# Wavelet gate, 1x1 convolution and layer norm: piece distance, order of ln, last-row loads, 1/sigma and last relu moved

## What was changed

Upper pieces run 10 steps ahead of the lower ones instead of 12. ScalarE does ln of an image behind both H copies of its step instead of between them. The last 6 rows of x come in eight loads, each for 16 images and all 6 rows, one per four images from image 16 on, instead of six loads, each for one row of all images, at images 10 to 15. At the hand-over ScalarE copies each tail unit's W result between square and ln of one of the last two images. In the output stage ScalarE starts ln and exp of the variances after the first instead of the second tile of the pair, VectorE reads the variances at the end of tile 1 instead of inside tile 2, and its refinement moves with it. The last 14 tiles get bias and relu on ScalarE instead of VectorE.

```diff
--- before.py
+++ after.py
@@ -36,7 +36,7 @@
 TP = TROWS * TIMG
 TGROUP = 64
 NTAIL = NIMG // TGROUP
-LAGS = 12
+LAGS = 10
 K_GATE = 0.1
 LN_EPS = 1e-5
 GATE_ONE = 1.0 + 1e-8 / K_GATE ** 2
@@ -349,9 +349,10 @@
                 sp.dma_start(m_dram[:, 0, :], zero_row[:]).then_inc(pads_out, 16)
                 sp.dma_start(m_dram[:, MPAD - 1, :], zero_row[:]).then_inc(pads_out, 16)
 
-            def load_tail(r):
-
-                sp.dma_start(x_last[r * TIMG:(r + 1) * TIMG], x_tail[:, :, H - TROWS + r, :]).then_inc(tail_in, 16)
+            def load_tail(g):
+
+                sp.dma_start(x_last[:, bass.ds(g, 1), :], x_tail[:, bass.ds(g, 1), H - TROWS:, :].rearrange(
+                    "i g r w -> r i (g w)")).then_inc(tail_in, 16)
 
             def store_m(i, u):
 
@@ -378,9 +379,11 @@
                 if i == 2 * XB + 1:
                     sp.wait_ge(ready, WREADY)
                     sp.dma_start(tail_band[:], c_bands[0:TP, nb + ns:]).then_inc(tail_in, 16)
-                if i > 2 * XB + 1:
-                    load_tail(i - 2 * XB - 2)
-            with sp.Fori(4, NIMG // XB) as p:
+            with sp.Fori(4, 4 + NIMG // TIMG) as p:
+                for k in range(XB):
+                    image(p, k)
+                load_tail(p - 4)
+            with sp.Fori(4 + NIMG // TIMG, NIMG // XB) as p:
                 for k in range(XB):
                     image(p, k)
 
@@ -617,7 +620,7 @@
                                                 start=(k == 0), stop=(k == 3), skip_group_check=True)
                     last.then_inc(w_done, 1)
 
-            pe.wait_ge(tail_in, 16 * (TROWS + 1))
+            pe.wait_ge(tail_in, 16 * (NIMG // TIMG + 1))
             for i in range(NTAIL):
                 h_tail(i)
             for i in range(NTAIL):
@@ -796,11 +799,10 @@
                     squares(*ago(i4, s, 2))
                 if after:
                     copy_h(*ahead, 1)
-                if two:
-                    log(*ago(i4, s, 2))
                 if after:
                     copy_h(*ahead, 3)
                 if two:
+                    log(*ago(i4, s, 2))
                     exp(*ago(i4, s, 2))
                 copy_sd(i4, s, 0)
 
@@ -818,13 +820,13 @@
             for i in range(NTAIL):
                 for q in (1, 3):
                     copy_h(last + 1, i, q, TGROUP // TIMG * TP)
-            for s in range(XB - 2, XB):
-                squares(last, s)
-                log(last, s)
-                exp(last, s)
             for i in range(NTAIL):
+                squares(last, XB - 2 + i)
                 for blk in range(2):
                     copy_sd(last + 1, i, blk)
+                log(last, XB - 2 + i)
+                exp(last, XB - 2 + i)
+            for i in range(NTAIL):
                 squares(last + 1, i)
                 log(last + 1, i)
                 exp(last + 1, i)
@@ -863,8 +865,8 @@
                             square_y(p, t)
                         elif not first:
                             square_y(p - 1, 2 * TPS + t)
-                    if k % TPS == 2 and not (first and k == 2):
-                        first_rsqrt(2 * p + k // TPS - 1, 1 - k // TPS, first)
+                        if t % TPS == 0 and not (first and t == 0):
+                            first_rsqrt(2 * p + t // TPS - 1, 1 - t // TPS, first)
                     if not (last and k == tiles - 2):
                         copy_q(p, k + 2)
 
@@ -878,6 +880,10 @@
             square_y(TRIPS, TPS - 2)
             square_y(TRIPS, TPS - 1)
             first_rsqrt(STEPS - 1, 0, False)
+            for k in range(TPS - LAG, TPS):
+                act.wait_ge(norm_done, 2 * TPS * TRIPS + k + 1)
+                nc.scalar.activation(z_tile(k), z_tile(k), ACT.Relu, bias=lnb_col[:]
+                                     ).then_inc(relu_done[k % TPS // RG], 16)
 
 
         @block.vector
@@ -1070,26 +1076,25 @@
                     if k % 2 == 0 and not (last and k == tiles - 2):
                         copy_q(p, k + 2)
                     if stats and at == 2:
-                        read_variance(n, 1 - u, first)
+                        newton(n, 0)
+                        newton(n, 1)
                     if stats and at == 4:
                         split_r(n, 1 - u, 0)
+                        split_r(n, 1 - u, 1)
                     if k >= LAG:
                         normalise(p, k - LAG)
                     elif not first:
                         normalise(p - 1, k - LAG + 2 * TPS)
-                    if stats and at == 2:
-                        newton(n, 0)
-                        newton(n, 1)
-                    if stats and at == 3:
-                        newton(n, 2)
-                    if stats and at == 4:
-                        split_r(n, 1 - u, 1)
                     if at == 1 and not last:
                         row_weights_of(p + u, 1 - u, first and u == 0)
                     if k >= LAG:
                         relu(p, k - LAG)
                     elif not first:
                         relu(p - 1, k - LAG + 2 * TPS)
+                    if stats and at == 1:
+                        read_variance(n, 1 - u, first)
+                    if stats and at == 3:
+                        newton(n, 2)
 
             row_weights_of(0, 0, first=True)
             copy_q(0, 0)
@@ -1105,7 +1110,6 @@
                 split_r(STEPS - 1, 0, part)
             for k in range(TPS - LAG, TPS):
                 normalise(TRIPS, k)
-                relu(TRIPS, k)
 
 
 # ---- launch: one core; inputs and outputs as the reference has them ----
```

## What the kernel has to compute

```python
def _dwt_last(x):                     # one db4 step along the last axis, symmetric padding
    xe = jnp.pad(x, [(0, 0)] * (x.ndim - 1) + [(7, 7)], mode='symmetric')[..., 1:]
    y = lax.conv_general_dilated(xe.reshape(-1, 1, L), [lo, hi], window_strides=(2,), padding='VALID')
    return y[..., 0, :], y[..., 1, :]
B, C, H, W = x.shape                  # 2, 64, 512, 512, float32
aW, dW = _dwt_last(x)
_, u_LH = _dwt_axis(aW, -2)
u_HL, _ = _dwt_axis(dW, -2)
gm = jnp.sqrt(u_LH ** 2 + u_HL ** 2 + 1e-08)
g = 1.0 / (1.0 + gm ** 2 / 0.1 ** 2)
up = lambda t: jax.image.resize(t, (B, C, H, W), method='linear')
u_k = x + up(g * u_LH) + up(g * u_HL)
y = jnp.einsum('bchw,oc->bohw', u_k, conv_w) + conv_b[None, :, None, None]
t = jnp.moveaxis(y, 1, -1)
mu = jnp.mean(t, axis=-1, keepdims=True)
var = jnp.mean((t - mu) ** 2, axis=-1, keepdims=True)
t = (t - mu) / jnp.sqrt(var + 1e-5) * ln_w + ln_b
return jnp.moveaxis(jax.nn.relu(t), -1, 1)
```

## Where the time went without the edit

| what | value |
|---|---|
| median of 3 runs (lowest, highest) | 1953.88 us (1953.27, 1964.02) |
| profiled execution, own time | 1960.61 us |
| its span | 1958.9 us |
| TensorE busy | 1763.1 us (90%) |
| VectorE, ScalarE, GpSimd busy | 1373.8, 1391.2, 583.6 us |
| 120 to 660 us: TensorE, ScalarE, VectorE busy; DMA share | 478.54, 460.44, 437.80 of 540 us; 0.82 |
| 760 to 1880 us: TensorE, ScalarE, VectorE busy; DMA share | 1077.58, 788.10, 790.51 of 1120 us; 0.93 |
| 690 to 740 us (hand-over): clock granted to TensorE | 0.50 to 0.77 |
| 80 to 100 us and 100 to 120 us: DMA share, GB/s | 1.11, 206 and 1.09, 226 |

### Profiler output for the unedited kernel

How to read it: one execution, slowest core, us unless ns; L and a number is a source line. 1 busy time by engine, 2 the same in 40 slices (tenths; PEclk the granted TensorE clock), 3 DMA queues, 4 the chain that set the end, 5 groups by cost and what they waited for, 6 DMA issues and landing times.

```text
span 1958.9 us, 131540 instructions
## 1 busy us (share of the span) xinstructions
PE 1763.1 (90%) x53696; PEld 1330.7 (68%) x53696; DVE 1373.8 (70%) x2804; ACT 1391.2 (71%) x2341; POOL 583.6 (30%) x1054
## 2 busy tenths in 40 slices
PE   6778888888888868999999999999999999999993
PEld 6778888888888866566666666666666666666661
DVE  2668888888888832677776777777777677677775
ACT  3668888888888836667677667767767767777671
POOL 0000000000000000445544544544544554454455
PEclk8899999999999968999999999999999999999996
DMA  5898888888888847899999999999999999999974
GB/s 185 195 239 262 264 268 262 260 264 262 268 262 262 260 118 177 262 292 293 288 286 295 289 286 289 297 285 290 289 294 281 296 289 284 287 293 289 295 226 121
DMA packets 285566, 514.44 MB, mean 263 GB/s; under 512 B 36568, under 2 KB 200792, under 8 KB 285528
## 3 DMA queue, kind: packets, MB, share of 16 engines
q1 hardware_dynamic: 235320, 377.40, 64.7%
q0 software_dynamic: 50208, 136.52, 21.3%
HBM read 343.11 MB, written 170.66 MB: 262 GB/s over the span
## 4 chain that ended last, share of the span: by engine, by line
PE 35%; DMA 23%; issue 20%; DVE 14%; ACT 3%; POOL 2%; POOLq 1%; DVEq 1%; SPq 0%; ACTq 0%
DMA out_dram<-z 20%; PE banks L512 14%; PE banks L523 6%; PE banks L641 4%; PE banks L662 3%; PE banks L687 3%; DVE z L1062 3%; DVE z L1008 3%; PE banks L672 3%; DVE z L912 2%; DMA y<-in_x_dram 2%; PE banks L705 2%; DVE resid L919 2%; POOL out_dram L462 2%; ACT x_rows L749 2%
## 5 line engine op out<-in xcount | busy, mean ns | idle before, releaser
L462 POOL DMA_DIRECT2D out_dram<-z x1038 | 577.4, 557 | 634.2 <-DVE z L1008 345.5
L512 PE MATMUL banks<-bands,y 64*64 64x70 f32 x16384 | 524.9, 224 | 98.5 <-ACT x_rows L749 44.7
L512 PEld LDWEIGHTS banks<-bands,y 64*64 64x64 f32 x16384 | 490.5, 135 | 124.7 <-issue 118.3
L523 PE MATMUL banks<-sums,x_rows 64*64 64x70 f32 x16384 | 529.5, 224 | 4.3 <-issue 4.3
L1062 DVE TENSOR_TENSOR z<-banks,y 128x512 f32<-128x512 f32 x520 | 357.4, 687 | 244.5 <-ACT y L846 107.3
L523 PEld LDWEIGHTS banks<-sums,x_rows 64*64 64x64 f32 x16384 | 488.1, 135 | 7.0 <-issue 6.9
L846 ACT ACTIVATE y<-banks,b_scaled,lnw_col 128x512 f32<-128x512 f32 x520 | 409.8, 788 | 0.0
L836 ACT COPY q_sb<-banks 128x384 f32<-128x384 f32 x260 | 124.6, 479 | 354.6 <-PE banks L641 354.6
L672 PEld LDWEIGHTS banks<-up_w,q_sb 64*64 64x64 f32 x10400 | 267.9, 133 | 144.6 <-issue 144.6
L842 ACT ACTIVATE y_sq<-banks,b_cent 128x512 f32<-128x512 f32 x520 | 361.3, 695 | 1.4 <-PE banks L672 0.6
L641 PE MATMUL banks<-w_rows,m_rows 128*64 128x128 f32 x5200 | 343.5, 279 | 13.7 <-DVE w_rows L1001 13.7
(11 more groups left out here) (39 smaller groups left out, 1242.8 us busy)
## 6 DMA issues: line engine op xcount, KB each, us to landing
x_rows<-in_x_dram SPq DMA_DIRECT2D x526, 256.0 KB, 5.9
out_dram<-z POOLq DMA_DIRECT2D x1038, 128.0 KB, 5.6
y<-in_x_dram SPq DMA_DIRECT2D x256, 512.0 KB, 4.6
m_rows<-m_scratch SPq DMA_DIRECT2D x260, 259.0 KB, 4.5
m_scratch<-m_out SPq DMA_DIRECT2D x128, 259.0 KB, 4.2
sums<-in_bands_dram SPq DMA_DIRECT2D x1, 536.0 KB, 9.0
x_rows<-in_spread_dram SPq DMA_DIRECT2D x1, 512.0 KB
m_scratch<-m_out POOLq DMA_DIRECT2D x12, 32.4 KB, 4.1
```

The source lines that it names most:

```text
L462: pool.dma_start(out[b, :, bass.ds(low + g, 1), :].rearrange("c h w -> c (h w)"), z[g * C:(g + 1) * C, u if r >= 0 else 1 - u, t, :]).then ...
L512: last = nc.tensor.matmul(h_bank(q)[HB * c:HB * c + HB, :, HB * k + at:HB * k + at + n], x_in[rows, s, k, P * q + HB * c:P * q + HB * c + HB],
L523: last = nc.tensor.matmul(w_bank(v)[HB * c:HB * c + HB, :, HB * (k // 2) + at:HB * (k // 2) + at + QW], hfilt[rows, s % 2, q, 1 - f, P * b ...
```

## Measured

The edit saved 5.2% of the run time.

| what | before | after |
|---|---|---|
| median of the runs timed together | 1954.61 us | 1856.95 us (1848.81 to 1860.11, 4 runs) |
| ratio to before, 95% interval | 1 | 0.9484 (0.9441 to 0.9528) |
| span of the profiled execution | 1958.9 us | 1858.4 us |
| first matmul of the tail units (end of the filter stage) | 696.28 us | 632.62 us |
| first matmul of the output stage | 736.37 us | 673.83 us |

The kernel is 5.2% faster, by about 98 us, which is more than the range given. In the spans the filter stage gives 63.7 us, the hand-over takes 1.1 us more (41.2 for 40.1 us), the output stage gives 38.0 us. The profiled execution was the longest of the four of the kernel after (1860.11 us), so differences between traces are some us apart from those between medians.

What follows compares the result with a forecast made beforehand. The prediction took TensorE to bound both long stages. Filter stage -33, early loads -7, output stage -28, hand-over about -4 and end -1 summed to -73 us, 1881, shaded to 1889 us, range 1862 to 1928.

Steps and rivals of the forecast that it cites:

- the term of -33 us: Filter stage: four fifths of TensorE's 0.39 us copy wait per image over 128 images, 39 us, less 6 us.
- 6 us for lower pieces that wait for their upper ones: Filter stage: a loss of 6 us, as lower pieces now wait for their upper ones, set against 39 us gained.
- the strongest way to the other side: Filter stage, lag ten: eight groups per image each wait 0.1 us, 100 us in all, about 1985 us; slower side 0.06.
- Both mechanisms named for it: Filter stage: ln behind both copies frees the second copy of a wait and 0.73 us; smaller lag frees banks sooner.
- 0.28 us per image: Filter stage: two steps less between upper and lower pieces free each bank about 0.28 us sooner.
- -7 us: Early filter stage, 20 to 120 us: spreading last-row loads over 32 images removes about half of TensorE's 15.8 us x wait.
- the second term: Early filter stage: the gain from spreading the loads of last rows over 32 images, sized at 7 us.
- -28 us: Output stage: VectorE's earlier bank read removes a 0.64 us wait per step, 41 us in all, less 0.2 us per step.
- a loss of 0.2: Output stage: ScalarE's ln and exp before the second tile's two passes lose an estimated 0.2 us per step.
- -4 us: Hand-over: about 4 us saved, since the second tail filter no longer waits behind two images' ln and exp.
- 1 us was forecast for the end: End of the kernel, paced by GpSimd's issues: 1 us saved.
- The shade of 8 us: Whole kernel: the forecast was moved from the terms' sum of 1881 us to 1889 us.

## Afterwards

### Why the prediction was right on the side and too small in size

The kernel became 98 us faster (ratio 0.9484, 0.9441 to 0.9528), where 65 us had been forecast and 26 to 92 us had been allowed. The main cause is the filter stage, which ends 63.7 us sooner in the trace: two cuts into one ring of waits gave 47 us of it (679.9 to 632.6 us with both undone and then done), the other shape and time of the last-row loads 16 us (696.3 to 679.9 us). The output stage gave 38 us, the hand-over took 1 us. By the medians of all executions the two cuts are worth 53 us and the loads 14.

- **Who bounds the filter stage.** The prediction said TensorE, standing 0.39 us per image for ScalarE's copy of H, and took four fifths of that. In fact the 5.00 us of an image were a ring: energies, ln, ScalarE's copy, the next product on TensorE, VectorE's copy, residual, energies. Its chain of waits closes in 4.98 us. With fourteen steps between upper and lower pieces and ln between the copies it closes in 5.21 us, and an image takes 5.17. There the chain goes round it in every image. At twelve steps it does so in about half of the images and otherwise follows TensorE's own order of work, a second path of about the same length. TensorE's wait for the copy was a good measure of what could be gained, if taken whole: 0.39 us per image against 0.40 gained. In the kernels run behind it, 0.64, 0.44 and 0.18 us of that wait per image (fourteen, twelve and ten steps, ln between the copies) stand beside image times 0.60, 0.43 and 0.14 us above the changed kernel's. Between 150 and 600 us TensorE's idle time fell from 0.56 to 0.22 us per image and its busy time from 4.41 to 4.34. In all 0.40 us per image were gained, not 0.31 less a loss.
- **The failing step** is the term of -33 us, four fifths of the copy wait less 6 us for lower pieces that wait for their upper ones. It measured -47 us. The whole wait, 0.39 us in each of 128 images, is 50 us: the discount of a fifth had no row behind it, and it does not show. Nor do the 6 us: with ten steps between the pieces no such wait appears; the strongest way to the other side, 0.1 us at each of eight groups, which was to give 1985 us, is absent as well. TensorE's idle time before the H matmuls sums up to 25.2 us between 120 and 620 us. Of these 14.1 are for x, and 10.7 are spent waiting for nothing that the profile shows, less than the 14.3 of before. Part of the gain went into the new wait for x.
- **Both mechanisms named for it were real, but they are not additive.** With ln put between the copies again alone the kernel took 1874.55 us, with a lag of twelve alone 1872.62, with both 1910.13. Each alone earns 36 to 38 us, both together 53. The two steps that were said to be worth 0.28 us per image are worth 0.29 us when ln stands in the ring (5.00 to 4.71 us), and 0.09 us when it doesn't (4.66 to 4.57).
- **The loads of last rows.** The prediction took half of TensorE's early wait for x, 15.8 us, and so -7 us. With the old loads put back alone the kernel took 1870.88 us, 14 us more, and the stage ended 16.8 us later. It is the second term that was sized too low. The row counts only waits that the trace lays at the door of x. The crowded windows show more: between 80 and 120 us TensorE was busy for 28.5 of 40 us before, for 28.9 with the old loads put back, and for 38.2 now. Whether the shape of the loads or their later times does it was not tried.
- **The output stage.** -28 us measured -38 (35 of it up to the last tiles, 3 at the end). The wait for VectorE's read went nearly whole (0.64 to 0.03 us per step), and the step became 0.52 us shorter (18.18 to 17.66 us), where the prediction had 0.64 less a loss of 0.2. The loss from ScalarE's earlier ln does not show: with ScalarE's move undone the step is the same (17.65 us) and the kernel took 1856.47 us, so that move was not needed either. VectorE's read had stood behind its copy of q (TensorE's product of the rows of m) out of the banks, which waits for TensorE; that this place held it is read from the order of the code and the timelines, and the read was not moved alone.
- **The hand-over.** -4 us measured +1.1. The changed kernel and the six that were run from it, all with the new order, took 40.5 to 42.5 us here, the kernel before 40.1. So the 4 us did not come, and the new order costs a little, if anything. The chain of waits after, pieces of 632.62 to 673.83 us, and the stores in question, after and before:

```profile
632.62 13.92 PE banks L601 x64
...
651.58 9.35 DMA m_scratch<-m_out
...
661.90 1.08 ACT y_sq L770
...
673.83 2.41 PE banks L644 x20
...
651.58 5.07 SPq L360 DMA_DIRECT2D m_scratch<-m_out  x2
...
715.20 1.33 SPq L359 DMA_DIRECT2D m_scratch<-m_out  x2
```

  The W filters of the tail no longer stand in the chain. But ln of the last but one image now comes behind the first tail unit's copies, and its result is later: the two stores issued from 651.58 us lie 5.07 us from start to end, where they took 1.33 us in the kernel before. They have landed 9.35 us after the first was issued, and that opens the buffer which the first tail unit's result needs; the second unit's square, energies, ln and gate follow in series until 673 us. This is read from the two traces; the old order was not run alone.
- **The last relu on ScalarE.** 1 us was forecast for the end; from the last upsampling matmul to the end it is 37.5 us, against 40.9. The share of the relu in that was not tried by itself.
- **The shade of 8 us** from the sum (1881 to 1889) went the wrong way, as every large term had been taken low.

The Trainium skill, "Perfetto Trace Analysis", section "Optimization Strategy", says to find the gaps on the engine of interest and the semaphore each one waits for. Here that leads to ScalarE's copy and 0.39 us per image, close to the 0.40 gained. Following the chain a full turn adds which other pieces stand on the same path, and that their cuts do not add.

### What to carry to other kernels

Where a stage repeats with one fixed time and no engine is busy for all of it (ScalarE 4.3 of 5.0 us), follow the chain of waits for one whole turn and add it up: if it closes on the time of the stage's unit, every piece on it counts until the next limit stands, and a distance between software-pipelined pieces is one of the pieces. Count two cuts into one ring together, not each by itself: together they gave about the wait that the ring had left on TensorE, the next in line, 0.39 us per image. Take such a wait whole, or give a row for each discount. The next limit here looks to be TensorE itself, 4.34 of 4.57 us busy, with the transfers at a share of 0.94. An instruction that waits, in an engine that works in order, for another engine's result holds all that comes after it; move the one that others wait for ahead of it.

### What the runs showed of the hardware

- While loads of 256 KB into 16 partitions are in flight, the core's transfers pass 109 to 116 GB/s for long stretches. Between 80 and 120 us of the kernel before, such a load takes 12.9 us (median) from issue to landing, and the loads of x among them 8.7 us, against 4.5 us in the undisturbed stage (200 to 600 us). The eight loads into 96 partitions come between 116.8 and 248.2 us, and an image takes 4.7 us from 120 to 200 us (34 copies in 80 us) and 4.6 from 200 to 400 us (87 in 200).
- The transfers carried 290 GB/s at a share of 0.94 in the filter stage after, and 288 at 0.95 in the output stage, with little waiting of TensorE for either (0.12 us per image for x).
- The clock granted to TensorE stood at one of two levels, 1.00 (2.4 GHz) and 0.50 (1.2 GHz). In the kernel after it was 1.00 until 626 us. TensorE had been busy for 2.4 of the 6 us before that, with nothing from 622 to 624 us. Then it was 0.50 until 650 us although TensorE was busy all the time, the 13.9 us of the tail's first matmuls included. It was 1.00 again from there to 660 us, and 0.50 from 662 to 680 us, after TensorE had stopped near 656 us. In the steady output stage it was 1.00, and it fell again behind 1824 us, when TensorE had been busy for 0.4 to 0.6 of each us since 1822.
- The output stage's group of 20 matmuls took 2.41 us at 673.83 us (clock 0.50), 1.41 us at 680.63, across the rise, and 1.24 us from 684.57 on (1.00): the hand-over's price reaches into the first pairs.
